# One gather in eight groups by SyncE rows, column copies moved to the front, two fixed column buffers

**Profiler page.** How to read it: one execution, slowest core, us unless ns; L and a number is a source line. 1 busy time by engine, 2 the same in 40 slices (tenths; PEclk the granted TensorE clock), 3 DMA queues, 4 the chain that set the end, 5 groups by cost and what they waited for, 6 DMA issues and landing times.

```text
span 2040.4 us, 40976 instructions
## 1 busy us (share of the span) xinstructions
PE 1481.9 (73%) x7574; PEld 844.8 (41%) x7574; DVE 1574.1 (77%) x9178; ACT 974.5 (48%) x3641; POOL 1470.1 (72%) x1558
## 2 busy tenths in 40 slices
PE   1588887777767766667667667777777777788887
PEld 1245554344434433334334334444444444344444
DVE  7577776787788787788878878878878778887755
ACT  5245553445455455445454545545544545544433
POOL 7777777777777777777777777777777777777502
PEclk6699998989899999999999999889898898989988
DMA  6622225222222222222222222222222222222101
GB/s 191 125 58 59 58 58 55 56 54 53 54 53 53 58 51 55 54 53 53 54 53 53 53 54 58 53 54 53 53 53 52 53 59 48 58 53 63 41 21 43
DMA packets 171954, 118.82 MB, mean 58 GB/s; under 512 B 34531, under 2 KB 145500, under 8 KB 171708
## 3 DMA queue, kind: packets, MB, share of 16 engines
q0 software_dynamic: 48896, 50.12, 13.8%
q1 hardware_dynamic: 122668, 65.87, 12.1%
q10 hardware_dynamic: 144, 0.63, 0.1%
HBM read 106.68 MB, written 6.40 MB: 55 GB/s over the span
## 4 chain that ended last, share of the span: by engine, by line
DVE 43%; issue 18%; POOL 12%; DVEq 12%; PE 11%; ACT 2%; DMA 1%; POOLq 0%; ACTq 0%
DVE xcol L746 13%; POOL hrow L440 12%; DVE onehot L776 8%; DVE bn L721 7%; DVE cen L734 4%; DVE node_in L705 4%; DVEq L743 4%; DVEq L744 3%; DVEq L696 2%; PE l L946 2%; DVEq L776 1%; PE agg L981 1%; DVE st L730 1%; PE l L964 1%; DVE st L727 1%
## 5 line engine op out<-in xcount | busy, mean ns | idle before, releaser
L440 POOL DMA_INDIRECT hrow<-h_tab,src_tab x1488 | 1410.6, 948 | 453.3 <-issue 450.9
L746 DVE COPY xcol<-node_in x2304 | 343.3, 149 | 203.8 <-issue 172.8
L946 PE MATMUL l<-h,w 128*128 128x512 f32 x392 | 237.1, 689 | 293.5 <-ACT h L548 293.4
L776 DVE TENSOR_SCALAR onehot<-iota,dst_tab,rstd 128x64 f32<-128x64 f32 x1564 | 378.7, 337 | 1.4 <-issue 1.3
L531 ACT ACTIVATE h<-l,w 128x512 f32<-128x512 f32 x196 | 134.5, 686 | 442.6 <-PE l L973 388.8
L981 PE MATMUL agg<-onehot,cen 128*64 128x64 f32 x3128 | 224.5, 225 | 118.4 <-DVE onehot L776 118.1
L981 PEld LDWEIGHTS agg<-onehot,cen 128*64 128x64 f32 x3128 | 197.3, 138 | 158.4 <-DVE onehot L776 144.0
L946 PEld LDWEIGHTS l<-h,w 128*128 128x128 f32 x392 | 60.2, 193 | 455.3 <-ACT h L548 452.8
L512 ACT ACTIVATE xcol<-node_in x2304 | 237.9, 185 | 6.2
L964 PE MATMUL l<-xT,w 128*128 128x512 f32 x392 | 237.3, 692 | 0.0
L995 PE MATMUL l<-h,w 128*128 128x512 f32 x392 | 220.9, 646 | 0.1
(11 more groups left out here) (162 smaller groups left out, 1703.1 us busy)
## 6 DMA issues: line engine op xcount, KB each, us to landing
arow<-in_edge_attr_dram SPq DMA_DIRECT2D x195, 256.0 KB
hrow<-h_tab,src_tab POOLq DMA_INDIRECT x1488
node_in<-zeros SPq DMA_DIRECT2D x1, 3328.0 KB, 25.0
xn<-in_x_dram SPq DMA_DIRECT2D x3, 1024.0 KB, 10.3
h_tab<-hn SPq DMA_DIRECT2D x3, 1024.0 KB
out_dram<-hn SPq DMA_DIRECT2D x12, 256.0 KB, 2.1
nat<-in_src_dram SPq DMA_DIRECT2D x1, 768.0 KB
nat<-in_dst_dram SPq DMA_DIRECT2D x1, 768.0 KB
```

The costliest lines, as they stand in the source:

```text
L440: pool.indirect_dma_start(out=hrow[0:n, g % SLOTS, j, :], out_offset=None, in_=table, in_offset=bass.IndirectOffsetOnAxis(ap=indices(j)[0: ...
L746: last = nc.vector.tensor_copy(xcol[0:H, bass.ds(m, 1), p:p + 1].rearrange("d o p -> d (o p)"), node_in[H:P, bass.ds(col_rows[p - p0], 1)])
L776: last = nc.vector.tensor_scalar(onehot[:, j, q, :], iota[:, :], dst_tab[:, bass.ds(i * CPG - CPG + q // 2, 1), q % 2:q % 2 + 1], rstd[:, ...
L946: pe.matmul(ps_l2[:, 0:m], wl2[:, :], h1[:, 0:m], start=True, stop=True).then_inc(s_l2, 1)
```

**Old kernel.**

| | us |
|---|---|
| median of 3 runs | 2043.13 |
| the profiled execution: its own time | 2042.25 |
| its span in the trace | 2040.4 |
| VectorE busy | 1574.1 (77%) |
| TensorE matmul busy | 1481.9 (73%) |
| GpSimd busy | 1470.1 (72%) |
| ScalarE busy | 974.5 (48%) |
| first and last start of a column copy on VectorE | 384.4 and 1808.4 |

**Computes.**

```python
h = relu(layernorm(x))
msg = concat([h[src], edge_attr])            # 200000 x 128
msg = mlp1(msg)                              # 3 dense+relu layers, a layernorm, 1 dense layer
agg = segment_sum(msg, dst, 12500)
return x + h + mlp2(concat([h, agg, u[0]]))
```

**Change tried.** For one more group of each eight (`OWN`, two before `COLG`) the last tile is no longer gathered by GpSimd. SyncE loads 16 row numbers into registers in each iteration and issues 16 DMAs of one row each into a buffer of its own (`own`, two copies); GpSimd gathers the tile beside it into the same buffer. The column numbers are loaded as 16-bit values instead of 32-bit ones. `xcol` has two fixed buffers instead of one for each turn of eight groups, so a copy's output has a fixed address. The columns are split 24, 24, 16, 16, 16, 16, 16 instead of 20, 20, 20, 20, 16, 16, 16. VectorE copies its columns at the start of an iteration, ahead of the statistics. ScalarE takes the root behind the second eviction.

```diff
+    OWN = I1 + 5
+    EACH = P // SLOTS
-    COLUMNS = [(0, 20), (20, 40), (40, 60), (60, 80), (80, 96), (96, 112), (112, 128)]
+    COLUMNS = [(0, 24), (24, 48), (48, 64), (64, 80), (80, 96), (96, 112), (112, 128)]
+    for m in range(TURNS):
+        HANDED[OWN + m * SLOTS] = (TILES - 1,)
-        col_src = [source_row(0), source_row(64)]
+        own_src = source_row(32)
+        col_src = [source_row(r, P // 2).rearrange('o m p -> o (m p)').bitcast(mybir.dt.uint16).rearrange('o (m p) -> o m p', p=P) for r in (0, 64)]
-        xcol = sb("xcol", [P, TURNS, P])
+        own = sb("own", [P, 2, 2, H])
+        xcol = sb("xcol", [P, 2, P])
 # SyncE
-            with sp.Fori(33, GROUPS - 2, 2) as g:
-                load_attr(g, 1)
-                load_attr(g + 1, 0)
+            sp.wait_ge(s_ownix, 16)
+            own_regs = [sp.alloc_register(f"own_row{c}") for c in range(EACH)]
+            with sp.Fori(0, LOOPS) as n:
+                for k in range(2):
+                    first = OWN + k * SLOTS
+                    for q in range(SLOTS):
+                        load_attr(n * LOOP + (first - 7 + q), (first - 7 + q) % 2)
+                        if q == 0:
+                            sp.wait_ge(s_tra, n * LOOP + (first - LOOP + 1))
+                        sp.reg_load(own_regs, own_src[0:1, bass.ds(n * 2 + k, 1), q * EACH:(q + 1) * EACH])
+                        own_rows = [sp.snap(r, min_val=0, max_val=N - 1) for r in own_regs]
+                        for e in range(EACH):
+                            p = q * EACH + e
+                            sp.dma_start(own[p:p + 1, k, 1, :], h_tab[bass.ds(own_rows[e], 1), :]).then_inc(s_own[k], 16)
+            for g in range(OWN - 7 + TURNS * SLOTS, GROUPS - 1):
+                load_attr(g, g % 2)
 # GpSimd, gather()
+                    beside_own = j == TILES - 2 and HANDED.get(g) == (TILES - 1,)
+                    to = own[0:n, (g - OWN) // SLOTS % 2, 0, :] if beside_own else hrow[0:n, g % SLOTS, j, :]
 # ScalarE, edge_iter(): in front of "if after" before, now behind the second eviction (s_h1)
+                lo, hi = RAW_T if isinstance(i, int) and i + 1 < RAWS else OUT_T, ALLT if mid else OUT_T
+                act.wait_ge(s_var, i + 2)
+                root_step(P, lo, hi).then_inc(s_root, 1)
                 columns(1)
 # VectorE, edge_iter(): behind the centring before, now ahead of the statistics
+                if cols is not None:
+                    p0, p1, m, x = cols
+                    dve.reg_load(col_regs[0:p1 - p0], col_src[0][:, bass.ds(m, 1), p0:p1])
+                    col_rows = [dve.snap(r, min_val=0, max_val=N - 1) for r in col_regs[0:p1 - p0]]
+                    if p0 == 0:
+                        dve.wait_ge(s_l0, i - 8)
+                    for p in range(p0, p1):
+                        last = nc.vector.tensor_copy(xcol[0:H, x, p:p + 1],
+                                                     node_in[H:P, bass.ds(col_rows[p - p0], 1)])
 # TensorE, edge_iter()
+                    if owned is not None:
+                        m, count = owned
+                        pe.wait_ge(s_own[m], count)
+                        last = pe.transpose(ps_ta[:, (CPG - 1) * P:CPG * P],
+                                            own[:, m, :, :].rearrange("p t d -> p (t d)"), ident[:, :])
```

More of the change, by code:

```diff
@@ L62, in gnn_layer @@
     I2 = I1 + LOOPS * LOOP
+    OWN = I1 + 5
+    EACH = P // SLOTS
     COLG = I1 + SLOTS - 1
-    COLUMNS = [(0, 20), (20, 40), (40, 60), (60, 80), (80, 96), (96, 112), (112, 128)]
-    COLS_MOST = 20
+    COLUMNS = [(0, 24), (24, 48), (48, 64), (64, 80), (80, 96), (96, 112), (112, 128)]
+    COLS_MOST = 24
     PAD = -float(1 << 22)
@@ L113, in gnn_layer, with source_row @@
         assert TURNS * P <= NBE * HALF * H
-        def source_row(r):
-            return hn[r:r + 1, :, :].rearrange("o a d -> o (a d)")[:, 0:TURNS * P].bitcast(i32).rearrange("o (m p) -> o m p", p=P)
-        col_src = [source_row(0), source_row(64)]
+        def source_row(r, width=P):
+            return hn[r:r + 1, :, :].rearrange("o a d -> o (a d)")[:, 0:TURNS * width].bitcast(i32).rearrange("o (m p) -> o m p", p=width)
+        own_src = source_row(32)
+        col_src = [source_row(r, P // 2).rearrange('o m p -> o (m p)').bitcast(mybir.dt.uint16).rearrange('o (m p) -> o m p', p=P) for r in (0, 64)]
         nat = sb("nat", [P, 2, CBLK, CHUNK], i32)
@@ L194, in gnn_layer @@
         s_hn, s_hnv = sem("s_hn"), sem("s_hnv")
+        s_own, s_ownix = [sem("s_own0"), sem("s_own1")], sem("s_ownix")
         s_colix, s_cold = sem("s_colix"), sem("s_cold")
@@ L258, in tile_sources, with tile_halves @@
             return src[e0:e0 + TURNS * SLOTS * GROUP].rearrange("(o m e) -> o m e", o=1, e=SLOTS * GROUP)[:, :, t:CHUNK:2]
+        def tile_halves(g, t):
+            e0 = g * GROUP + (CPG - 1) * CHUNK
+            return src[e0:e0 + TURNS * SLOTS * GROUP].bitcast(mybir.dt.uint16).rearrange(
+                "(o m e) -> o m e", o=1, e=2 * SLOTS * GROUP)[:, :, 2 * t:2 * CHUNK:4]
         block = ctx.enter_context(nc.Block())
@@ L371, in _ @@
             with nc.allow_non_contiguous_dma("every other value"):
+                sp.dma_start(own_src, tile_sources(OWN, 1)).then_inc(s_ownix, 16)
                 for t in range(2):
-                    sp.dma_start(col_src[t], tile_sources(COLG, t)).then_inc(s_colix, 16)
-            with sp.Fori(33, GROUPS - 2, 2) as g:
-                load_attr(g, 1)
-                load_attr(g + 1, 0)
+                    sp.dma_start(col_src[t], tile_halves(COLG, t)).then_inc(s_colix, 16)
+            sp.wait_ge(s_ownix, 16)
[14 more added lines that the diff above has]
+                load_attr(g, g % 2)
             g = GROUPS - 1
@@ L439, in gather @@
                 for j, n in taken(g):
+                    beside_own = j == TILES - 2 and HANDED.get(g) == (TILES - 1,)
+                    to = own[0:n, (g - OWN) // SLOTS % 2, 0, :] if beside_own else hrow[0:n, g % SLOTS, j, :]
                     pool.indirect_dma_start(
-                        out=hrow[0:n, g % SLOTS, j, :], out_offset=None, in_=table,
+                        out=to, out_offset=None, in_=table,
                         in_offset=bass.IndirectOffsetOnAxis(ap=indices(j)[0:n, :], axis=0)).then_inc(s_hg[g % SLOTS], 16)
@@ L508, in columns @@
                     if cols is not None:
-                        p0, p1, m = cols
+                        p0, p1, m, x = cols
                         half = (p1 - p0) // 2
                         for p in range(p0 + c * half, p0 + (c + 1) * half):
-                            act.activation(xcol[H:P, bass.ds(m, 1), p:p + 1].rearrange("d o p -> d (o p)"),
+                            act.activation(xcol[H:P, x, p:p + 1],
                                            node_in[H:P, bass.ds(col_rows[p - p0], 1)], ACT.Copy)
@@ L531, in edge_iter @@
                     act.activation(h0[:, 0:n], ps_l0[:, 0:n], ACT.Relu, bias=bias1[:, 0:1]).then_inc(s_h0, 1)
-                lo, hi = RAW_T if isinstance(i, int) and i + 1 < RAWS else OUT_T, ALLT if mid else OUT_T
-                act.wait_ge(s_var, i + 2)
-                root_step(P, lo, hi).then_inc(s_root, 1)
                 if after:
@@ L571, in _ @@
                     edge_iter(n * LOOP + (I1 + r), (I1 + r) % 2, True, True, None, True,
-                              COLUMNS[r % SLOTS] + (n * 2 + r // SLOTS,) if r % SLOTS < len(COLUMNS) else None, r % SLOTS == SLOTS - 1)
+                              COLUMNS[r % SLOTS] + (n * 2 + r // SLOTS, r // SLOTS) if r % SLOTS < len(COLUMNS) else None, r % SLOTS == SLOTS - 1)
             act.wait_ge(s_flag, 1)
@@ L706, in add_window @@
                                                 ALU.add).then_inc(s_add, 1)
+                if cols is not None:
+                    p0, p1, m, x = cols
+                    dve.reg_load(col_regs[0:p1 - p0], col_src[0][:, bass.ds(m, 1), p0:p1])
[5 more added lines that the diff above has]
+                                                     node_in[H:P, bass.ds(col_rows[p - p0], 1)])
+                    if p1 == P:
+                        last.then_inc(s_cold, 1)
                 base = i * 8 + 8
@@ L740, in edge_iter @@
                                                    ALU.max, ALU.add).then_inc(s_xs, 1)
[L741 to L749, removed]
                 if agg:
@@ L829, in _ @@
                 for r in range(LOOP):
-                    edge_iter(n * LOOP + (I1 + r), (I1 + r) % 2, False, True, 2, None, COLUMNS[r % SLOTS] + (n * 2 + r // SLOTS,) if r % SLOTS < len(COLUMNS) else None)
+                    edge_iter(n * LOOP + (I1 + r), (I1 + r) % 2, False, True, 2, None, COLUMNS[r % SLOTS] + (n * 2 + r // SLOTS, r // SLOTS) if r % SLOTS < len(COLUMNS) else None)
             dve.wait_ge(s_flag, 1)
@@ L938, in attrs_turned, with edge_iter @@
                 last.then_inc(s_trb, 1)
-            def edge_iter(i, k, s, gathered, opens, mid, agg, attrs, nodes, colled=None):
```

(12 more changed lines are left out.)

**Outcome.** The kernel now needs 21.4% more time.

The changed kernel took 2478.03 us, median of 4 runs (2473.09 to 2482.06), against 2041.77 us for the kernel before in the same rounds: a ratio of 1.2135, 95% interval [1.2106, 1.2164]. It is 436 us slower.

A forecast was written before the change was run, and what follows sets the result against it. VectorE and GpSimd, running almost level, were taken to bound the kernel. VectorE's 20 to 28 us against GpSimd's 22.5 us gave about 21 us off, so 2022 us, range 2008 to 2056.

The forecast's parts named there:

- the pricing of the register loads: VectorE, before the column copies: register loads now stand behind the one-hot operations and may run under their end; no separate time given.
- the gain of 20 us from copying first: VectorE: copies ahead of the statistics give work while TensorE and ScalarE finish the transposed tile; 20 of 28.4 us waits gone.
- sum of 20 to 28 us for VectorE: VectorE's total gain from copies first, register loads under the one-hot operations and fixed buffers: 20 to 28 us.
- The root behind the second eviction: ScalarE's root should come in time during the centring (0.67 us); about a microsecond of wait in the iteration without copies.
- The gather taken from GpSimd: One gather fewer per turn of eight groups: 18 x 1.25 = 22.5 us off GpSimd's run, floor about 2020 us.
- The way to the other side: SyncE's 16 rows, if each costs an edge load's 0.65 us: 11 us an iteration, near 2200 us; slower 0.24.
- the fixed buffer: VectorE's column copies: a fixed buffer takes one computed address from every copy; no row prices it.

**Why the prediction was wrong.**

The main cause of the slowdown is the 16-bit column numbers. A register load of 16 numbers on VectorE took 3.60 us at 16 bits and 1.10 us at 32; of 24 numbers 5.38 and 1.61 us. A turn of eight groups has five loads of 16 and two of 24: 5 x 3.60 + 2 x 5.38 = 28.7 us against 8.7 us, so 20.0 us a turn and 360 us in 18 turns, on the engine that had no slack. With 32-bit numbers and all else of the change in place the kernel took 2087.2 instead of 2478.0 us; the stretch in which columns are copied was 354.5 us shorter and began 37.8 us earlier; the kernel before with 16-bit numbers alone took 2445.5 us, 402 us more than without. With ScalarE's numbers alone at 16 bits it took 2110.1 us, so 368 of the 391 us go with VectorE's numbers, the one-time transfer that fetches them included.

**The step that failed first** is the pricing of the register loads. The prediction saw them as most of the 202.5 us for which VectorE stood idle in front of its column copies, said that they "may run under" the end of the one-hot operations, and gave the change of their width no time of its own. The profile before had the duration of the load (1.10 us for 16, 1.35 for 20) but nothing at 16 bits; a narrower value was silently taken as no dearer. The Trainium skill, in "Runtime: NRT & Kernel Launch", section "Instruction fetch mechanics", puts a register load at about 200 ns a register, speaking of the runtime's own loads from HBM. At 16 bits the runs come near that, from on-chip memory too: (5376 - 3596) / 8 = 223 ns for each further number. At 32 bits they differ, (1612 - 1099) / 8 = 64 ns, and there the measurement decides.

**The second step that failed** is the gain of 20 us from copying first. The prediction took 28.4 us of idle ahead of the statistics as waits for TensorE that copies would cover; the row it read puts only 5.4 us of them down to TensorE and 22.9 us to issue. Its sum of 20 to 28 us for VectorE shows no row for the last 8, and it took all 144 iterations to copy columns, where 126 do. In the chain of waits of the kernel before, eight of these gaps stand 160 us apart, once per pass of the 16-iteration loop, 2.0 to 2.3 us each:

```profile
538.11 2.28 issue
...
698.40 2.16 issue
...
858.40 2.25 issue
...
1018.34 2.06 issue
1178.10 2.16 issue
1338.10 2.04 issue
1497.78 1.98 issue
...
1657.69 2.28 issue
```

No engine is waited for there; the loop jumps back, and its own instructions (L828) stand on both sides of the gap, at 1017.55 and 1020.40 us for the fourth. The Trainium skill, in "Runtime: NRT & Kernel Launch", section "Instruction fetch mechanics", says that a taken branch whose target is outside the fetched window stalls until it is fetched; the period agrees, though no run here tells that cause from another. Copying first did not remove this idle: with 32-bit numbers and the copies first, gaps of 1.8 to 2.3 us still came once in each pass, now in front of the copies. And copying first was not a gain but a loss: with 32-bit numbers, moving the copies back behind the centring took the kernel from 2087.2 to 2010.3 us. Two idles of VectorE that the move had opened closed again. In front of the statistics the register loads of the columns follow those of the window addresses, and 1.50 us of a load of 16 lay open where 1.08 us does behind the centring; over the stretch with copies, the idle in front of them fell from 257.4 to 182.9 us, 19 us of which only moved back to the statistics. And the idle for ScalarE's root fell from 52.6 to 16.3 us. It comes once in a turn, in the iteration without copies, in both orders; why it is longer there with the copies first is not shown. VectorE's idle fell by some 90 us in all, with the engine busy for 6.5 us more, and the stretch became 84 us shorter.

**The root behind the second eviction** was forecast as harmless, with about a microsecond of wait in the iteration without copies. With 32-bit numbers and the copies first it was 52.6 / 18 = 2.9 us in the mean. But putting the root ahead again gave 2093.8 us, no gain: TensorE then waited 335.5 instead of 106.6 us for the second eviction (400 to 1800 us), which stood behind the root, and TensorE's granted clock was lower, 0.86 against 0.92. With the copies in their old place the late root made VectorE wait for less than a microsecond in a turn; whether the move gains there was not run.

**The gather taken from GpSimd** did what the sum said where it could: in the kernel with 32-bit numbers and the copies back, the last gather started at 1900.5 us instead of 1921.0, 20.5 us earlier against the 22.5 forecast. There GpSimd set the end: its gathers waited 1.5 us for TensorE, and 50.8% of the chain between 1780 and 1860 us lies on them. In the changed kernel it was worth nothing, because GpSimd had slack there (it waited 407.4 us for TensorE). What it brings by itself in the faster arrangement was not tried.

**The way to the other side** that the prediction priced was SyncE: one row as dear as an edge load, 0.65 us, an iteration of 11 us, near 2200 us. The time did go that way, but not by that road. A row with a computed address took 0.40 us and an edge load also 0.40, and SyncE, with its row numbers, was occupied for about 6.45 + 1.8 + 0.4 = 8.7 us of an iteration, the 1.8 us being the loading of row numbers, which had no term in that sum; it waited 520.5 us for TensorE in the loop. With 32-bit numbers, leaving the rows out made the kernel 9 us faster: the copies began 13 us earlier, with one transfer fewer ahead of the loop, and took 3 us longer.

**Not counted at all** was the start: the transfers of row and column numbers held the issue of an edge load back, TensorE waited 43.3 us, and the first copy came 59.3 us later than before. With 32-bit numbers TensorE waited 7.7 us there, and the first copy came 21.5 us later than before; without the rows too it came 8.7 us later. So of the 59.3 us some 38 go with the width and some 13 with the rows.

**Named without a price** was the fixed buffer, one computed address fewer in each copy. It looks like the main gain of the change: 20 copies took 3.24 us in the kernel before (first line), 16 take 2.05 us with the fixed buffer and 32-bit numbers (second line), 0.162 against 0.128 us each. By that estimate it is 0.034 x 2304 = 78 us of VectorE.

```profile
1754.22 3.24 DVE L746 COPY xcol<-node_in  x20 [1.40 <-issue]
1035.96 2.05 DVE L745 COPY xcol<-node_in 64x1 f32 x16 [1.50 <-issue]
```

With 32-bit numbers and the copies in their old place the stretch with copies was 64.5 us shorter than before, and the kernel 30 us faster, as the copies began 22.7 us later and more time fell behind them. By itself the fixed buffer was not run.

**What to carry to other kernels.**

When an instruction stream loads indices or addresses into registers, price those loads from the sequencer's rows, by number and by width; a busy share doesn't show them, and narrowing the values can multiply them. Before a wait is promised as a gain, look at when it occurs: idle marked as issue that comes once in each pass of a loop is likely the loop's, and not another engine's. Work that is moved to cover one wait can open others elsewhere in the loop, so a move needs a forecast of what it uncovers.

**What the runs showed of the hardware.**

- A register load of 16-bit values costs 223 ns for each further value on VectorE, of 32-bit values 64 ns; ScalarE is alike (3.41 us for 16 at 16 bits, 1.02 us for 16 at 32 bits in the changed kernel with 32-bit numbers).
- A copy of one column with a register address in both input and output needs 93 ns of register operations in the median and issues every 0.162 us; with a fixed output it needs 57 ns and issues every 0.128 us. The copy's own 149 ns did not change.
- At each jump back of the 16-iteration loop VectorE stands 2.0 to 2.3 us.
- SyncE issues a one-row DMA with a computed address every 0.40 us.
- The two transfers of 2304 column numbers each held SyncE's queue longer as 2-byte than as 4-byte elements, and far longer behind a third such transfer: with none ahead, 3.7 us at 4 bytes (the kernel before) and 12.0 us at 2 bytes (the same with 16-bit numbers); behind the transfer of the row numbers, 16.2 and 21.6 us (the changed kernel with 32-bit numbers and as it is).
